# Quantized feed-forward at the end of a decoder: rounded values turned in fp32, the next gate product ahead of the down projection

### What is the reference?

```python
def _quant_weight(w):
    scale = jnp.mean(jnp.abs(w)) + EPS
    wq = jnp.clip(jnp.round(w / scale), -1.0, 1.0)
    return (wq, scale)

def _quant_act(x):
    s = jnp.max(jnp.abs(x), axis=-1, keepdims=True) / 127.0 + EPS
    xq = jnp.clip(jnp.round(x / s), -128.0, 127.0)
    return (xq, s)

def _qlinear(x, w):
    wq, ws = _quant_weight(w)
    xq, xs = _quant_act(x)
    y = jnp.einsum('bsi,oi->bso', xq, wq)
    return y * xs * ws
...
# x is normalized, then (256 -> 1024, 1024, -> 256):
# x + qlinear(silu(qlinear(n, w_gate)) * qlinear(n, w_up), w_down)
```

### What was edited?

The rounded and clipped values stay in fp32 with `MAGIC` added; TensorE turns them against the fp32 identity, and the eviction from PSUM takes `MAGIC` off while it writes bf16 (it was a plain copy). The bf16 copies ahead of the turns (`small_rows` and the pass that made `t_hq`, and VectorE's for the first rows) and the bf16 identity are gone. The turned product now fills two PSUM banks (4 and 5, one buffer; before, bf16 in bank 4 or 7) and the down projection goes to bank 6 or 7 (5 or 6). TensorE's loop is now up of tile s, gate of tile s+1, turn of tile s-2, down of tile s-3. The evictions of turned products come two tiles, not four, behind the silu in ScalarE's program.

```diff
@@ -207,11 +206,9 @@
         t_up_q = t_wq[1].rearrange("p (k n) -> p k n", k=KH)
         t_down_q = t_wq[2].rearrange("p (k n) -> p k n", k=HB)
         t_xr = view("C", 16, [NT, D])
-        t_xq = view("C", 24, [NT, D], BF16)
         t_xqT = view("C", 28, [KH, TOK], BF16)
         t_h = [view("C", 32 + 4 * i, [HID]) for i in range(2)]
         t_gate = [view("C", 40 + 4 * i, [HID]) for i in range(2)]
-        t_hq = [view("C", 48 + 2 * i, [HID], BF16) for i in range(2)]
         t_r = [view("C", 56 + 4 * i, [HID]) for i in range(2)]
         t_hqT = [view("C", 2 * i, [HB, 128], BF16) for i in range(2)]
         magic_col, unmagic_col = small[:, 40:41], small[:, 41:42]
...
@@ -819,15 +816,9 @@
                                           bias=magic_col)
                 last.then_inc(sem("t_xr"), 1)
 
-            def small_rows(g):
-                act.wait_ge(sem("t_xc"), g)
-                act.activation(t_xq[:, 2 * g:2 * g + 2, :], t_xr[:, 2 * g:2 * g + 2, :], ACT.Identity,
-                               bias=unmagic_col).then_inc(sem("t_xq"), 1)
-
             def turned_rows(g):
                 act.wait_ge(sem("t_xtr"), g + 1)
-                act.activation(t_xqT[:, :, 256 * g:256 * g + 256],
-                               ps[:, 4 + g, 0:256].bitcast(BF16).rearrange("p (k n) -> p k n", k=KH), ACT.Copy)\
+                act.activation(t_xqT[:, :, 256 * g:256 * g + 256], tiles2(4 + g), ACT.Identity, bias=unmagic_col)\
                     .then_inc(sem("t_xT"), 1)
 
             last_rstd(0)
...
@@ -835,7 +826,7 @@
             turned_rows(0)
             last_rstd(2)
             last_rstd(3)
-            for s in range(NT + 4):
+            for s in range(NT + 2):
                 if s < NT:
                     act.wait_ge(sem("t_g"), s + 1)
                     act.wait_ge(sem("t_sc"), s // 2 + 1)
...
@@ -843,32 +834,24 @@
                         act.wait_ge(sem("t_prod"), s - 1)
                     act.activation(t_gate[s % 2], pair(0), ACT.Silu, scale=small[:, 56 + s:57 + s])\
                         .then_inc(sem("t_gate"), 1)
-                if 1 <= s <= 3:
-                    small_rows(s)
                 if s <= 2:
                     rounded_rows(s + 1)
                 if 1 <= s <= NT:
                     t = s - 1
                     act.wait_ge(sem("t_hr"), t + 1)
                     if t >= 2:
-                        act.wait_ge(sem("t_hq"), t - 1)
+                        act.wait_ge(sem("t_htr"), t - 1)
                     act.activation(t_r[t % 2], t_h[t % 2], ACT.Identity, scale=small[:, 80 + t:81 + t],
                                    bias=magic_col).then_inc(sem("t_round"), 1)
-                if 2 <= s <= NT + 1:
-                    t = s - 2
-                    act.wait_ge(sem("t_clip"), t + 1)
-                    if t >= 2:
-                        act.wait_ge(sem("t_htr"), t - 1)
-                    act.activation(t_hq[t % 2], t_r[t % 2], ACT.Identity, bias=unmagic_col).then_inc(sem("t_hq"), 1)
                 if 1 <= s <= 3:
                     turned_rows(s)
-                if s >= 4:
-                    t = s - 4
+                if s >= 2:
+                    t = s - 2
                     act.wait_ge(sem("t_htr"), t + 1)
                     if t >= 2:
                         act.wait_ge(sem("t_dn"), t - 1)
-                    act.activation(t_hqT[t % 2], ps[:, 4 + 3 * (t % 2), :].bitcast(BF16)
-                                   .rearrange("p (k n) -> p k n", k=HB), ACT.Copy).then_inc(sem("t_hT"), 1)
+                    act.activation(t_hqT[t % 2].rearrange("p k n -> p (k n)"), pair(4), ACT.Identity,
+                                   bias=unmagic_col).then_inc(sem("t_hT"), 1)
 
 
         @block.tensor
...
@@ -1400,12 +1383,11 @@
             cross(1, beside_x1)
 
             def turn_rows(g):
-                pe.wait_ge(sem("t_xq"), g + 1)
-                xt = ps[:, 4 + g, 0:256].bitcast(BF16).rearrange("p (k n) -> p k n", k=KH)
+                pe.wait_ge(sem("t_xc"), g + 1)
                 for k in range(KH):
                     for a in range(2):
-                        last = pe.transpose(xt[:, k, 128 * a:128 * a + 128],
-                                            t_xq[:, 2 * g + a, 128 * k:128 * k + 128], identb[:, :])
+                        last = pe.transpose(tiles2(4 + g)[:, k, 128 * a:128 * a + 128],
+                                            t_xr[:, 2 * g + a, 128 * k:128 * k + 128], ident[:, :])
                 last.then_inc(sem("t_xtr"), 1)
 
             def widen(t, w, at, name):
...
@@ -1415,45 +1397,55 @@
                                          w[:, k, 512 * c:512 * c + 512], start=(k == 0), stop=(k == KH - 1))
                 last.then_inc(sem(name), 1)
 
+            def gate(s):
+                pe.wait_ge(sem("t_xT"), s // 2 + 1)
+                if s == 0:
+                    pe.wait_ge(sem("ln_var"), 4 * 5 + 2)
+                else:
+                    pe.wait_ge(sem("t_gate"), s)
+                widen(s, t_gate_q, 0, "t_g")
+
+            def up(s):
+                if s == 0:
+                    pe.wait_ge(sem("ln_var"), 4 * 5 + 4)
+                else:
+                    pe.wait_ge(sem("t_prod"), s)
+                widen(s, t_up_q, 2, "t_u")
+
+            def turn_products(t):
+                pe.wait_ge(sem("t_clip"), t + 1)
+                if t >= 1:
+                    pe.wait_ge(sem("t_hT"), t)
+                for k in range(HB):
+                    last = pe.transpose(ps[:, 4 + k // 4, 128 * (k % 4):128 * (k % 4) + 128],
+                                        t_r[t % 2][:, 128 * k:128 * k + 128], ident[:, :])
+                last.then_inc(sem("t_htr"), 1)
+
+            def down(t):
+                pe.wait_ge(sem("t_hT"), t + 1)
+                if t < 2:
+                    pe.wait_ge(sem("t_xT"), 3 + t)
+                else:
+                    pe.wait_ge(sem("y_done"), t - 1)
+                for k in range(HB):
+                    last = pe.matmul(ps[:, 6 + t % 2, 0:D], t_hqT[t % 2][:, k, :], t_down_q[:, k, :],
+                                     start=(k == 0), stop=(k == HB - 1))
+                last.then_inc(sem("t_dn"), 1)
+
             turn_rows(0)
             pe.wait_ge(sem("t_wq"), 12)
-            for s in range(NT + 4):
+            gate(0)
+            for s in range(NT + 3):
                 if s < NT:
-                    pe.wait_ge(sem("t_xT"), s // 2 + 1)
-                    if s == 0:
-                        pe.wait_ge(sem("ln_var"), 4 * 5 + 2)
-                    else:
-                        pe.wait_ge(sem("t_gate"), s)
-                    widen(s, t_gate_q, 0, "t_g")
-                if 3 <= s <= NT + 2:
-                    t = s - 3
-                    pe.wait_ge(sem("t_hq"), t + 1)
-                    if t == 1:
-                        pe.wait_ge(sem("t_xT"), 4)
-                    if t >= 2:
-                        pe.wait_ge(sem("t_hT"), t - 1)
-                    ht = ps[:, 4 + 3 * (t % 2), :].bitcast(BF16)
-                    for k in range(HB):
-                        last = pe.transpose(ht[:, 128 * k:128 * k + 128], t_hq[t % 2][:, 128 * k:128 * k + 128],
-                                            identb[:, :])
-                    last.then_inc(sem("t_htr"), 1)
-                if s < NT:
-                    if s == 0:
-                        pe.wait_ge(sem("ln_var"), 4 * 5 + 4)
-                    else:
-                        pe.wait_ge(sem("t_prod"), s)
-                    widen(s, t_up_q, 2, "t_u")
+                    up(s)
                 if 1 <= s <= 3:
                     turn_rows(s)
-                if s >= 4:
-                    t = s - 4
-                    pe.wait_ge(sem("t_hT"), t + 1)
-                    if t >= 2:
-                        pe.wait_ge(sem("y_done"), t - 1)
-                    for k in range(HB):
-                        last = pe.matmul(ps[:, 5 + t % 2, 0:D], t_hqT[t % 2][:, k, :], t_down_q[:, k, :],
-                                         start=(k == 0), stop=(k == HB - 1))
-                    last.then_inc(sem("t_dn"), 1)
+                if s + 1 < NT:
+                    gate(s + 1)
+                if 2 <= s <= NT + 1:
+                    turn_products(s - 2)
+                if s >= 3:
+                    down(s - 3)
 
 
         @block.vector
...
@@ -1869,14 +1861,13 @@
             for t in range(2):
                 last = dve.tensor_scalar(t_xr[:, t, :], xn[:, t, :], xrs[:, t:t + 1], 127.0, ALU.mult, ALU.min)
             after(last)
-            after(dve.tensor_scalar(t_xr[:, 0:2, :], t_xr[:, 0:2, :], -128.0, MAGIC, ALU.max, ALU.add))
-            dve.tensor_scalar(t_xq[:, 0:2, :], t_xr[:, 0:2, :], MAGIC, None, ALU.subtract).then_inc(sem("t_xq"), 1)
+            dve.tensor_scalar(t_xr[:, 0:2, :], t_xr[:, 0:2, :], -128.0, MAGIC, ALU.max, ALU.add).then_inc(sem("t_xc"), 1)
             added_rows(2)
             added_rows(3)
             row_scales(0)
             scaled_rows(1)
```

(17 more changed lines are left out.)

### What did one profiled run look like?

The page is one execution under the profiler, slowest core; times in us unless marked ns, Lnnn a source line. Parts: engine busy times, 40 slices in busy tenths (PEclk is TensorE's granted clock), DMA queues, the critical chain, the costliest instruction groups (busy, mean ns, idle before and its releaser), DMA issues.

```text
span 982.5 us, 12423 instructions
## 1 busy us (share of the span) xinstructions
PE 854.3 (87%) x5114; PEld 517.2 (53%) x5114; DVE 577.1 (59%) x706; ACT 441.6 (45%) x653; POOL 280.0 (28%) x128
## 2 busy tenths in 40 slices
PE   6688796886988899999999999998998889998665
PEld 3233332332454466666667666665884656666423
DVE  3799899899980333334225545448854443346674
ACT  3864565644416655555552212225553222222476
POOL 0189798898830000000000000001059920000000
PEclk9899899898999999999999999999699999999789
DMA  8566766569934000000000510030000000000001
GB/s 316 155 169 174 192 160 163 150 173 236 244 95 172 0 1 1 1 1 1 1 1 1 222 73 0 1 129 3 3 2 1 1 2 1 1 1 1 1 6 37
DMA packets 20264, 70.94 MB, mean 72 GB/s; under 512 B 3216, under 2 KB 4880, under 8 KB 18960
## 3 DMA queue, kind: packets, MB, share of 16 engines
q1 hardware_dynamic: 20208, 70.16, 24.3%
HBM read 66.34 MB, written 3.41 MB: 71 GB/s over the span
## 4 chain that ended last, share of the span: by engine, by line
PE 58%; DVE 11%; ACT 11%; DMA 7%; POOL 6%; issue 6%; SPq 0%; POOLq 0%; DVEq 0%; ACTq 0%
PE ps L1056 11%; PE ps L1144 11%; PE ps L1219 6%; PE ps L1203 5%; DMA region_b<-m_rows 4%; PE ps L1103 3%; POOL region_c L407 3%; PE ps L1125 3%; DMA region_c<-m_rows 3%; ACT region_c L652 2%; PE ps L1061 2%; DVE region_c L1574 2%; POOL region_b L407 2%; PE ps L897 2%; DVE ps L1569 2%
## 5 line engine op out<-in xcount | busy, mean ns | idle before, releaser
L1144 PE MATMUL ps<-region_c 128*128 128x256 f32 x512 | 122.0, 386 | 2.3 <-ACT region_c L652 2.3
L1144 PEld LDWEIGHTS ps<-region_c 128*128 128x128 f32 x512 | 99.2, 194 | 39.3 <-issue 24.5
L407 POOL TENSOR_TENSOR region_c<-region_c,region_b 128x1024 f32<-128x1024 f32 x42 | 102.9, 2457 | 56.7 <-DVE region_c L1574 52.5
L424 POOL TENSOR_TENSOR x<-x,region_a 128x2048 f32<-128x2048 f32 x1 | 4.5, 4526 | 384.7 <-DVE xn L1483 384.7
L945 PE MATMUL ps<-region_c,ident 128*128 128x512 f32 x168 | 88.1, 652 | 16.4 <-DVE region_c L1548 8.2
L1574 DVE TENSOR_TENSOR_SCAN region_c<-region_c,ps 128x1024 f32<-128x1024 f32 x43 | 97.8, 2282 | 1.2
L1651 DVE COPY region_b<-ps 128x512 f32<-128x512 f32 x32 | 21.3, 688 | 98.8 <-PE ps L1114 98.8
L1569 DVE TENSOR_TENSOR ps<-ps,region_c 128x1024 f32<-128x1024 f32 x52 | 63.1, 1214 | 7.4 <-PE ps L933 7.2
L1056 PE MATMUL ps<-xnT,region_c 128*128 128x512 f32 x128 | 62.7, 620 | 4.0 <-ACT region_c L652 4.0
L652 ACT ACTIVATE region_c<-ps 128x512 f32<-128x512 f32 x64 | 34.1, 597 | 66.1 <-PE ps L1125 66.1
L1056 PE MATMUL ps<-xnT,region_a 128*128 128x512 f32 x128 | 62.4, 610 | 0.8 <-ACT region_c L624 0.8
(11 more groups left out here) (224 smaller groups left out, 1576.4 us busy)
## 6 DMA issues: line engine op xcount, KB each, us to landing
region_b<-m_rows SPq DMA_DIRECT2D x43, 512.0 KB, 4.9
region_c<-m_rows SPq DMA_DIRECT2D x21, 512.0 KB, 4.7
xn<-m_brows SPq DMA_DIRECT2D x12, 512.0 KB, 4.3
region_a<-in_x_wo SPq DMA_DIRECT2D x2, 2048.0 KB, 12.8
m_rows<-region_b SPq DMA_DIRECT2D x4, 512.0 KB, 5.3
region_a<-in_x_wq SPq DMA_DIRECT2D x8, 256.0 KB, 7.4
region_b<-in_f_fc SPq DMA_DIRECT2D x1, 2048.0 KB, 8.3
region_b<-in_f_proj SPq DMA_DIRECT2D x1, 2048.0 KB, 12.9
```

The source lines that it names most:

```text
L407: pool.tensor_tensor(m_hc[u % 3], m_h[u % 3], m_cb[u % 3], ALU.mult).then_inc(sem("m_hc"), 1)
L1144: last = pe.matmul(tiles2(2 * (it // 4) + t // 2)[:, t % 2, :], o_T[:, a, 128 * t:128 * t + 128], wvo[:, 4 * (it % 4) + a, :], start=(it % ...
```

### What were the times without the change?

| | before |
|---|---|
| time, median of 3 runs | 981.67 us (979.06 to 982.18) |
| the profiled execution: its time, its span | 984.25 us, 982.5 us |
| its mean granted TensorE clock | 0.951 of full |
| PE (TensorE products) busy in the span | 854.3 us (87%) |
| DVE (VectorE) | 577.1 us (59%) |
| ACT (ScalarE) | 441.6 us (45%) |
| last part, from the first turn of rows to the span's end | 919.65 to 982.5 us |

### What happened to the run time?

The kernel now needs 1.1% less time.

| | before | changed |
|---|---|---|
| time, median of 4 runs | 981.92 us (979.06 to 983.64) | 972.71 us (970.66 to 973.82) |
| ratio | | 0.9894, 95% interval 0.9870 to 0.9917 |
| span of the profiled execution | 982.5 us | 971.1 us |

A forecast was written before the change was run, and what follows sets the result against it. It took a loop between ScalarE and TensorE to bound the last part, from the fifth tile on. Periods save 7.9 us, the drain about 2.5, the first tiles cost about 0.9: 9.5 us less, 972.3 us, range 968.3 to 977.0.

The forecast's parts named there:

- the three periods: Between the silus of tiles 4 and 7: three periods fall from 7.2 to 4.6 us each, saving 7.9 us.
- the drain after the last silu: From the last silu to the span's end, 16.2 us: loses two bf16 passes and the wait between, about 2.5 us.
- the first tiles: First four tiles, held by VectorE's row scaling: fp32 turns and earlier evictions ahead of silus 3 and 4 cost about 0.9 us.
- the period: Loop left after the change: silu 1.11, gate 1.03, fp32 turn 1.04, eviction 1.11, handover some 0.3; 4.6 us, an estimate.
- the 0.3 us of handover: Between the steps of the ScalarE and TensorE loop: some 0.3 us a period, within the 4.6 us.
- the bf16 pass gone and the gate put ahead of the down projection: Loop from the fifth tile on: removing 1.14 us a tile and reordering TensorE shorten the period from 7.2 to 4.6 us.
- The chain that it named for the changed kernel: Loop left between ScalarE and TensorE: silu, gate, fp32 turn, eviction and handover, 4.6 us.
- The clock: TensorE's clock, the doubt: averaged 0.79 of full in one stretch; less idling should give more of the full 2.4 GHz.
- The rival, TensorE at 1.2 GHz all through: TensorE's four products take 7.6 us a tile against 7.2 now; kernel about 985 us; slower given 0.02.
- VectorE: Beside the loop: VectorE's work of a tile, about 4.3 us, fits within the 4.6 us period.

### Why was the prediction right?

It forecast 972.3 us, range 968.3 to 977.0; the median is 972.71 us.

**Main cause.** The time fell from 981.92 to 972.71 us because the next gate product no longer waits for an eviction that ScalarE makes after the silu before it. The three periods between the silus of tiles 4 and 7 fell from 21.7 to 12.6 us in the traces, most of the 11.2 us that the last part lost there from its first silu on. With the order alone changed in the kernel before, and both bf16 passes and bf16 turn kept, they fell to 12.9 us and the kernel took 974.62 us. With the bf16 passes gone, but the gate queued behind the down projection and that behind the eviction of the same pass, as before, they fell to 15.8 us only and the kernel took 980.97 us. The two savings overlap: with the order alone changed, passes kept, the three periods take only 0.3 us more than in the changed kernel.

**The sum.** The prediction had the three periods save 7.9 us, the drain after the last silu 2.5, the first tiles cost 0.9: 9.5 us less. (With the figures as printed, 3 x (7.2 - 4.6) is 7.8; 7.9 follows from the unrounded 7.23. And 9.5 off the median of 981.67 is 972.2.) The traces have 9.1, 2.7 and 0.6: 11.2 us less. The medians differ by 9.2 us, and the interval of the ratio (0.9870 to 0.9917) is 8.1 to 12.8 us of 981.92, which holds both. Most of the gap between 9.2 and 11.2 is the trace of the kernel before: that execution took 984.25 us, 2.3 above its median. So it is partly luck that the forecast came within 0.4 us of the median: it was 1.7 us short of what the traces it was read from went on to show.

**The mis-sized term** is the period: 4.6 us was predicted, 4.20 measured. The four lengths were right (silu 1.11, gate 1.02, turn 1.04, eviction 1.11: 4.28 us), but the 0.3 us of handover was not there. The waits between the steps (0.15 from silu to gate, 0.04 from turn to eviction) are made up by overlaps: the turn starts 0.17 us before the gate's end and the silu 0.10 us before the eviction's. The Trainium skill, page "ScalarE: Activation LUTs", section "What ACT_TABLE_LOAD costs", states that activations back to back overlap by about 93 ns; this trace agrees, with 0.10 us.

**The step whose reason was incomplete.** The prediction had the saving come from two things, the bf16 pass gone and the gate put ahead of the down projection. The chain that it named for the changed kernel (silu, gate, turn, eviction) is the one in the trace. But in the changed kernel that order does nothing measurable: with the gate behind the down projection again the kernel took 971.13 us (969.03 to 972.93), with a period of 4.01 us. What frees the gate there is the distance: the down projection takes the product whose eviction stands one tile earlier in ScalarE's program, so it finds it ready. The prediction did not see that the diff moves this too (down projection of tile s-3 with the eviction of s-2, where both had been s-4). Order broke the loop with the passes kept, distance broke it with the passes gone, and one of the two is enough. Distance with the passes kept was not run.

**The bf16 passes**, 1.14 us a tile, did stand in the chain of the kernel before. With them gone and eviction, down projection and gate again one behind the other, the period was 5.25 us, against 6.2 in the kernel before when products that nobody reads filled TensorE's waits, both at a granted clock of 1.00: 0.9 us a period. The kernel gained only 1.0 us of 982.0 (interval of the ratio 0.9966 to 0.9994), because it lost 3.5 us among the first tiles, where its evictions come two tiles earlier, and 1.1 us in the drain, whose granted clock was 0.66. Beside a freed loop the difference is in the drain: 18.1 us with the passes (order alone changed, 974.62 us) and 13.5 without (972.71 us). How much of that is the passes, how much the evictions that come two tiles earlier and how much the clock (0.91 and 1.00) was not separated.

**The clock** was rightly seen as a term, without a size. In the kernel before, the granted clock was 0.84 of full from 945 to 967 us; the down projections after waits of 2.52 and 2.97 us took 1.89 us, those after other waits of 2.97 us 1.05. Two of them (L1454 is the down projection, L870 the eviction that it waits for):

```profile
948.86 1.89 PE L1454 MATMUL ps<-region_b,region_c 128*128 128x256 bf16 x8 [2.52 <-ACT region_c L870]
...
956.71 1.05 PE L1454 MATMUL ps<-region_b,region_c 128*128 128x256 bf16 x8 [2.97 <-ACT region_c L870]
```

With products that nobody reads in those waits, the clock was 1.00 and the periods took 18.6 us instead of 21.7: in these traces 3.1 of the 9.1 us are the clock, which fell in the loop's own waits, and the other 6.0 the loop at the full level. By the medians the fill was worth 2.5 us (interval of the ratio 0.9949 to 0.9995, which is 0.5 to 5.0 us). The rival, TensorE at 1.2 GHz all through and 985 us, did not come about: TensorE is busy 11.31 of 13.00 us in the loop after, at 1.00.

**VectorE** was said to fit beside the loop with 4.3 us a tile. It just does, because it needs less than that: with the gate last, its operations of a tile run from 949.61 to 953.62 us and the next begin at once; that is the whole period of 4.01 us. So there it sets the pace. In the changed kernel it is busy 12.29 of 13.00 us. The 4.3 us would not have fitted in the period of 4.20 us that was measured.

### What carries over to other kernels?

Two engines that each work in order can form a loop: one engine's queue holds a consumer ahead of the work that the other engine waits for. Ask which result the consumer needs, and whether that result is made before or after the hand-over of the same pass. Moving the consumer behind, or giving it a result one pass older, frees the loop, and here one of the two was enough. Price a pass that is taken out together with what the rewrite moves: without the bf16 pass three periods took 5.9 us less, yet with the loop kept the kernel gained 1.0 us, because the first tiles and the drain gave the rest back. And once the loop is free, look at the engine that was second: here VectorE needs 4.0 us of the 4.2 us period, so a shorter loop has 0.2 us a tile left to give.

### What did the hardware show that was not expected?

A turn in fp32 costs TensorE 0.43 us more than one in bf16 when blocks follow each other: eight blocks of 128x128 took 1.04 us against 0.61 us at the full clock. The eviction that takes off the constant and writes bf16 took 1.11 us against 1.01 for the plain copy from bf16.

The granted clock fell in waits of 2.5 to 3 us, in some passes and not in others: after 2.52 us of idle time the down projection took 1.89 us, after 2.97 us 1.05, and after 2.97 us the next time 1.89. Work without use in the wait paid for itself: 14 products, 1.69 us, in each of four tiles, made the kernel 2.5 us faster.
